# Third block's sparse experts routed and scattered in two halves, with the counts of other tiles taken by products on TensorE

### What does this kernel compute?

```python
def _L2_ffn_ref(inputs, gate_w, w1, w2):
    CAPACITY_FACTOR = 1.25
    tokens = inputs.reshape(-1, D)
    T = tokens.shape[0]
    E = gate_w.shape[0]
    C = int(CAPACITY_FACTOR * T / E)
    logits = tokens @ gate_w.T
    probs = jax.nn.softmax(logits, axis=-1)
    expert_idx = jnp.argmax(probs, axis=-1)
    mask = jax.nn.one_hot(expert_idx, E, dtype=jnp.int32)
    locations = jnp.cumsum(mask, axis=0) - 1
    mask = mask * (locations < C)
    loc_oh = jax.nn.one_hot(locations, C, dtype=probs.dtype)
    sec_mask = mask[:, :, None].astype(probs.dtype) * loc_oh
    combine_weights = probs[:, :, None] * sec_mask
    dispatch = jnp.einsum('tec,td->ecd', sec_mask, tokens)
    h = jax.nn.relu(jnp.einsum('ecd,edh->ech', dispatch, w1))
    expert_out = jnp.einsum('ech,ehd->ecd', h, w2)
    ans = jnp.einsum('tec,ecd->td', combine_weights, expert_out)
    return ans.reshape(orig_shape)
```

### Which lines change?

The third block's experts route in two halves of eight tiles. For each half, the logits, the softmax, the choice and the slots are made on their own, and the scatters of tiles 0 to 7 wait only for the first half's slots. The counts of the earlier tiles are no longer added up on VectorE: they are products with a matrix of ones on TensorE, 8 for the first half and 16 for the second, the triangle's product among them. The logits are read from PSUM by VectorE directly. The clearing of the zero tile goes from VectorE to GpSimd, in two parts; that of the gathered rows (`back`) goes behind the scatters. ScalarE copies all four turned quarters. The next layer's products are spread: two groups, two groups and four groups. The first loads of the next layer's context wait for the logits of the second half, which are the last ones, as before. Below, renamings and the allocation of tiles are left out.

```diff
@@ -2781,16 +2781,48 @@
 
     def pe(self, e, T):
         g, W, E, CAP, HC, free = self.g, self.g.W, self.E, self.CAP, self.HC, dict.fromkeys(range(8))
-        self.start_pe(e, T, free)
-        for q in range(NQ):
-            rows_pe(e, T, g, "f2_r", g.XT, W["f2_gwT"], q, 4 + q, free, [cols(8, q)],
-                    ("f2_logit_dve" if q % 2 else "f2_logit_act", q))
-        for w in T.due(free[0], ("f2_counts", 0)):
-            e.wait_ge(*w)
-        e.matmul(g.PS[:, 0, 0:NT * E], self.upto, self.selh, start=True, stop=False)
-        e.matmul(g.PS[:, 0, 0:NT * E], self.ones, self.beforeh, start=False, stop=True).then_inc(*T.done("f2_located", 0))
-        free[0] = ("f2_place", 0)
-        self.after.pe_products(e, T, free)
+        HT, N = NT // 2, NT // 2 * E
+        fence_before(e, T, self.n)
+
+        def turn(q):
+            cols_pe(e, T, g, 8, g.XN, free, range(4), warm=WARM, qs=(q,))
+            free[q] = ("cols_act", (8, q))
+
+        def logits(h):
+            for w in T.due(free[4 + h], ("cols_act", (8, 2 * h)), ("cols_act", (8, 2 * h + 1))):
+                e.wait_ge(*w)
+            for t in range(HT):
+                at = P * (HT * h + t)
+                k = e.matmul(g.PS[:, 4 + h, E * t:E * t + E], g.XT[:, at:at + P], W["f2_gwT"], start=True, stop=True)
+            k.then_inc(*T.done("rows_out", ("f2_r", h)))
+            free[4 + h] = ("soft_less", (8, h))
+
+        def located(h):
+
+            out, mine = g.PS[:, h, 0:N], self.chosen[:, h, E:E + N]
+            for w in T.due(free[h], ("f2_counts", h), ("f2_upto", 0)):
+                e.wait_ge(*w)
+            e.matmul(out, self.ones, self.chosen[:, h, 0:N], start=True, stop=False)
+            for t in range(HT if h else 0):
+                e.matmul(out.rearrange("p (t e) -> p t e", e=E), self.ones,
+                         spread(self.chosen[:, 0, E * t + E:E * t + 2 * E], [P, HT, E], 1), start=False, stop=False)
+            for d in range(2, HT):
+                e.matmul(g.PS[:, h, E * d:N], self.ones, mine[:, 0:N - E * d], start=False, stop=False)
+            k = e.matmul(out, self.upto, mine, start=False, stop=True)
+            k.then_inc(*T.done("f2_located", h))
+            free[h] = ("f2_place", h)
+
+        turn(0)
+        turn(1)
+        logits(0)
+        self.after.pe_products(e, T, free, range(2))
+        turn(2)
+        located(0)
+        turn(3)
+        logits(1)
+        self.after.pe_products(e, T, free, range(2, 4))
+        located(1)
+        self.after.pe_products(e, T, free, range(4, 8))
         for a in range(self.NST // 4):
             b = 1 + a
             for w in T.due(free[b]):
@@ -2824,13 +2856,13 @@
 
     def act(self, e, T):
         g, E = self.g, self.E
-        self.start_act(e, T)
-        for q in (0, 2):
-            for w in T.due(("rows_out", ("f2_r", q))):
-                e.wait_ge(*w)
-            e.copy(quarter(self.probs, q), four(g.PS[:, 4 + q, 0:4 * E])).then_inc(*T.done("f2_logit_act", q))
-        soft_act(e, T, 8, self.probs)
-        self.after.act_products(e, T)
+        fence_before(e, T, self.n)
+        e.copy(self.upto, g.C["upto"])
+        e.copy(self.ones, g.C["ones"]).then_inc(*T.done("f2_upto", 0))
+        for h in range(2):
+            cols_act(e, T, g, 8, g.XT, range(4), qs=(2 * h, 2 * h + 1))
+            soft_act(e, T, (8, h), self.probs[:, NT // 2 * h:NT // 2 * h + NT // 2, :])
+            self.after.act_products(e, T, (range(2), range(2, 8))[h])
         for a in (0, 2, 4):
             for w in T.due(("f2_turned", a)):
                 e.wait_ge(*w)
@@ -2844,14 +2876,20 @@
 
     def pool(self, e, T):
         g, t = self.g, self.g.t
-        self.start_pool(e, T)
-        e.memset(self.back, 0.0).then_inc(*T.done("f2_cleared", 0))
+        fence_before(e, T, self.n)
+        z = self.NSLOT // P * D // 2
+        e.memset(self.zero[:, 0:z], 0.0)
+        self.begin_pool(e, T, 0)
+        e.memset(self.zero[:, z:2 * z], 0.0).then_inc(*T.done("f2_zero", 0))
+        for q in range(1, NQ):
+            self.begin_pool(e, T, q)
         at = self.slot.bitcast(mybir.dt.uint32)
-        for w in T.due(("f2_slot", 0), ("f2_slots_in", "zero")):
-            e.wait_ge(*w)
         for i in range(NT):
+            for w in T.due(("f2_slot", i // (NT // 2)), ("normed", (8, i // 4)), ("f2_slots_in", "zero")):
+                e.wait_ge(*w)
             e.indirect_dma_start(t["slots_in"][:, :], bass.IndirectOffsetOnAxis(ap=at[:, i:i + 1], axis=0), g.XN[:, i, :], None,
                                  bounds_check=self.NSLOT - 1, oob_is_err=False).then_inc(*T.done("f2_scattered", i, 16))
+        e.memset(self.back, 0.0).then_inc(*T.done("f2_cleared", 0))
         self.after.pool_early(e, T)
         for w in T.due(("f2_stored0", self.E - 2), ("f2_stored1", self.E - 1), ("f2_cleared", 0)):
             e.wait_ge(*w)
@@ -2869,73 +2907,112 @@
     def dve_add(self, e, T, t):
 
         g = self.g
-        for w in T.due((f"f2_gathered{t // 4}", t // 4 * 4 + 3), ("f2_gates", 0)):
+        for w in T.due((f"f2_gathered{t // 4}", t // 4 * 4 + 3), ("f2_gates", 1)):
             e.wait_ge(*w)
         e.scalar_tensor_tensor(out=g.X[:, t, :], in0=self.back[:, t, :], scalar=self.gate[:, t:t + 1], in1=g.X[:, t, :],
                                op0=ALU.mult, op1=ALU.add).then_inc(*T.step())
 
     def dve(self, e, T):
         g, E, CAP, NSLOT = self.g, self.E, self.CAP, self.NSLOT
-        probs, sel, work = self.probs, self.sel, self.work
-        self.start_dve(e, T)
-        e.memset(self.zero, 0.0).then_inc(*T.done("f2_zero", 0))
-        for q in (1, 3):
-            for w in T.due(("rows_out", ("f2_r", q))):
-                e.wait_ge(*w)
...
-        soft_dve(e, T, 8, probs, E, self.soft)
-        e.tensor_copy(work, probs).then_inc(*T.step())
-        pick_dve(e, T, g, sel, work, NT, E, 1, self.room)
-        e.tensor_copy(self.selh, sel.rearrange("p t e -> p (t e)"))
-        before, other = self.before
-        e.memset(before[:, 0:1, :], 0.0).then_inc(*T.step())
-        e.tensor_copy(before[:, 1:NT, :], sel[:, 0:NT - 1, :]).then_inc(*T.step())
-        d = 1
-        while d < NT:
+        HT, N = NT // 2, NT // 2 * E
+        wide = [P, HT, E]
+
+        def half(ap, h):
+            return ap[:, HT * h:HT * h + HT]
+
+        def stats(q):
+            norm_stats_dve(e, T, 8, q, g.X, 1e-5, g.small)
+
+        def apply(q):
+            norm_apply_dve(e, T, 8, q, g.XN, g.X, g.small)
+
+        def less(h):
+            x, soft = g.PS[:, 4 + h, 0:N].rearrange("p (t e) -> p t e", e=E), half(self.soft, h)
+            for w in T.due(("rows_out", ("f2_r", h))):
+                e.wait_ge(*w)
+            e.tensor_reduce(soft, x, AXX, ALU.max).then_inc(*T.step())
             for w in T.due(T.prev()):
                 e.wait_ge(*w)
-            e.tensor_copy(other[:, 0:d, :], before[:, 0:d, :]).then_inc(*T.step())
-            e.tensor_tensor(other[:, d:NT, :], before[:, d:NT, :], before[:, 0:NT - d, :], ALU.add).then_inc(*T.step())
-            before, other, d = other, before, 2 * d
-        for w in T.due(T.prev()):
...
-            e.wait_ge(*w)
-        e.tensor_reduce(self.gate, probs, AXX, ALU.add).then_inc(*T.done("f2_gates", 0))
+            e.tensor_tensor(half(self.probs, h), x, spread(soft, wide, 2), ALU.subtract).then_inc(*T.done("soft_less", (8, h)))
+
+        def choose(h):
+            probs, soft, sel, key = (half(x, h) for x in (self.probs, self.soft, self.sel, self.key))
+            top, first = half(self.top, h), half(self.first, h)
+            for w in T.due(("soft_exp", (8, h))):
+                e.wait_ge(*w)
+            e.tensor_reduce(soft, probs, AXX, ALU.add).then_inc(*T.step())
+            for w in T.due(T.prev()):
+                e.wait_ge(*w)
+            e.reciprocal(soft, soft).then_inc(*T.step())
+            for w in T.due(T.prev()):
+                e.wait_ge(*w)
+            e.tensor_tensor(probs, probs, spread(soft, wide, 2), ALU.mult).then_inc(*T.step())
+            for w in T.due(T.prev()):
+                e.wait_ge(*w)
+            e.tensor_reduce(top, probs, AXX, ALU.max).then_inc(*T.step())
+            for w in T.due(T.prev()):
+                e.wait_ge(*w)
+            e.tensor_tensor(key, probs, spread(top, wide, 2), ALU.is_equal).then_inc(*T.step())
+            for w in T.due(T.prev()):
+                e.wait_ge(*w)
+            e.tensor_tensor(key, key, spread(g.C["ramp"][:, 0:E], wide, 1), ALU.mult).then_inc(*T.step())
+            for w in T.due(T.prev()):
+                e.wait_ge(*w)
+            e.tensor_reduce(first, key, AXX, ALU.max).then_inc(*T.step())
+            for w in T.due(T.prev()):
+                e.wait_ge(*w)
+            e.tensor_tensor(sel, key, spread(first, wide, 2), ALU.is_equal).then_inc(*T.step())
+            for w in T.due(T.prev()):
+                e.wait_ge(*w)
```

(96 more changed lines are left out.)

### What does the profiler show before the change?

How to read it: one execution, slowest core, us unless ns; L and a number is a source line. 1 busy time by engine, 2 the same in 40 slices (tenths; PEclk the granted TensorE clock), 3 DMA queues, 4 the chain that set the end, 5 groups by cost and what they waited for, 6 DMA issues and landing times.

```text
span 2071.0 us, 50593 instructions
## 1 busy us (share of the span) xinstructions
PE 1750.5 (85%) x20216; PEld 1179.8 (57%) x20216; DVE 1345.5 (65%) x3579; ACT 1045.4 (50%) x2706; POOL 905.2 (44%) x1086
## 2 busy tenths in 40 slices
PE   6678999999988789998878789999999996457596
PEld 4323556666654556654556666676776774135386
DVE  6799996576665555455681277666867776667422
ACT  5445664488764742233612356666666662125153
POOL 2243454556651524221513242226758666433533
PEclk9878999999999999999878999999999998766588
DMA  8000000100008100044033301100010000040197
GB/s 359 1 1 0 0 1 1 77 5 5 5 7 344 66 3 0 1 174 174 4 111 100 99 20 42 31 12 21 11 27 17 10 11 1 13 175 8 57 299 232
DMA packets 60428, 130.68 MB, mean 63 GB/s; under 512 B 16713, under 2 KB 38940, under 8 KB 54560
## 3 DMA queue, kind: packets, MB, share of 16 engines
q1 hardware_dynamic: 56896, 121.32, 16.4%
q0 software_dynamic: 3296, 6.12, 0.9%
HBM read 107.97 MB, written 20.12 MB: 62 GB/s over the span
## 4 chain that ended last, share of the span: by engine, by line
PE 53%; DVE 18%; issue 14%; ACT 8%; DMA 3%; POOL 2%; SPq 2%; POOLq 1%; DVEq 0%; ACTq 0%
PE PS L3245 4%; PE PS L2516 4%; PE PS L424 3%; PE PS L3292 3%; PE PS L3277 2%; PE PS L3276 2%; PE PS L3234 2%; PE PS L460 2%; PE PS L2316 2%; PE PS L1521 2%; PE PS L4243 2%; PE PS L4252 2%; PE PS L1082 1%; DVE arena L253 1%; PE PS L3284 1%
## 5 line engine op out<-in xcount | busy, mean ns | idle before, releaser
L321 POOL TENSOR_TENSOR arena<-arena 128x4 f32<-128x4 f32 (+3 forms) x109 | 118.9, 1091 | 382.7 <-DVE arena L264 259.9
L1655 POOL TENSOR_TENSOR arena<-arena 128x128 f32<-128x128 f32 x448 | 164.7, 405 | 51.9 <-PE PS L1703 16.3
L3360 ACT ACTIVATE arena<-PS,arena 128x289 f32<-128x289 f32 x256 | 127.8, 504 | 73.0 <-DVE arena L3474 69.9
L3474 DVE TENSOR_REDUCE arena<-PS 128x1 f32<-128x289 f32 x256 | 113.6, 455 | 71.9 <-PE PS L3245 67.3
L3245 PE MATMUL PS<-arena 128*128 128x289 f32 x512 | 150.6, 417 | 10.5 <-ACT arena L3360 7.6
L1258 POOL TENSOR_TENSOR arena<-arena 128x512 f32<-128x512 f32 x64 | 85.1, 1330 | 109.5 <-DVE arena L1403 109.5
L1610 ACT COPY arena<-PS 32x128 f32<-32x128 f32 x384 | 99.8, 260 | 20.5 <-PE PS L1511 16.5
L3245 PEld LDWEIGHTS PS<-arena 128*128 128x128 f32 x512 | 87.4, 191 | 34.6 <-ACT arena L3360 16.5
L3203 POOL TENSOR_TENSOR arena<-arena 128x1024 f32<-128x1024 f32 x14 | 33.0, 2359 | 159.8 <-ACT arena L3351 159.8
L3488 DVE TENSOR_TENSOR arena<-PS,arena 128x580 f32<-128x580 f32 x128 | 97.6, 762 | 4.4
L368 PE MATMUL PS<-arena 128*128 128x512 f32 x166 | 89.9, 677 | 9.5 <-DVEq L4559 8.7
(11 more groups left out here) (463 smaller groups left out, 4765.0 us busy)
## 6 DMA issues: line engine op xcount, KB each, us to landing
arena<-in_ctx SPq DMA_DIRECT2D x32, 1091.0 KB
arena<-in_f_w SPq DMA_DIRECT2D x39, 514.0 KB
arena<-in_ctx SPq DMA_DIRECT2D x16, 834.0 KB, 23.5
lists<-arena SPq DMA_DIRECT2D x8, 1040.0 KB, 12.1
arena<-in_f_w SPq DMA_DIRECT2D x32, 256.0 KB
arena<-in_ctx SPq DMA_DIRECT2D x16, 512.0 KB
arena<-in_mid SPq DMA_DIRECT2D x1, 3796.5 KB, 12.4
arena<-in_late SPq DMA_DIRECT2D x1, 3204.0 KB, 11.1
```

The lines of the kernel that those rows point to most:

```text
L321: e.tensor_tensor(x, x, half.broadcast_to(list(x.shape)), ALU.pow).then_inc(*T.done("norm_root", tag))
L1655: k = e.tensor_tensor(dst[:, b], spread(src[:, b, :], [P, HG, S], 1), spread(self.g.C["headmask"], [P, HG, S], 2), ALU.mult)
L3360: e.activation(self.weights(n, k, 0, UL), PS[:, self.score_bank(n, k), 0:UL], ACT.Exp, bias=self.st[:, h, k:k + 1], accum_out=self.st[:, h ...
L3474: e.tensor_reduce(self.st[:, n % 2, k:k + 1], PS[:, self.score_bank(n, k), 0:UL], AXX, ALU.max, negate=True).then_inc(*T.done("k3_least", ...
```

### How fast was the old version?

| | |
|---|---|
| time, median of 3 runs | 2063.73 us (2059.68 to 2071.89) |
| the profiled execution, its own time | 2072.85 us |
| its span in the profile | 2071.0 us |
| mean granted TensorE clock | 0.908 of full speed |
| busy: TensorE, VectorE, ScalarE, GpSimd | 85%, 65%, 50%, 44% |
| chain that ended last, by engine | TensorE 53%, VectorE 18%, issue 14%, ScalarE 8%, DMA 3%, GpSimd 2% |

### What was predicted before the run?

One chain was taken to bound the stage: VectorE's slots, sixteen GpSimd scatters, reload, TensorE's turns. Scatters ending ten us earlier, less some 0.5 us at the warming products, gave 9.5 us gain: 2054 us, range 2048 to 2061 us.

### Did it help?

The kernel needs nearly the same time, 0.43% less.

| | before | after |
|---|---|---|
| time, median of 11 runs each | 2065.35 us (2055.07 to 2073.47) | 2055.21 us (2048.35 to 2060.86) |
| ratio after to before | | 0.9957, 95% interval 0.9943 to 0.9972 |
| span of the profiled execution | 2071.0 us | 2053.4 us |
| mean granted TensorE clock in it | 0.908 | 0.917 |

The change made the kernel faster by 0.43%, which is 8.9 us of the median before (5.8 to 11.8 us by the interval).

The account below looks back on a forecast made before the run.

Parts of the forecast that it names:

- The chain is slots, sixteen scatters, reload, turns: Routing stage of the experts: slots at 1082.22 us, sixteen scatters 20.4 us, reload 7.18 us, TensorE's turns from 1112.2 us.
- The first scatter starts ten microseconds earlier: GpSimd's first scatter, after the first half's slots: at about 1073.3 us instead of 1083.31 us.
- the sum: Ahead of the first scatter: softmax to 1065 us, choice and slots 5 us, two quarters 2 us, product under 1 us.
- The second half's slots are ready in time: Between the halves' scatters: second half's slots ready near 1082 us, eight scatters last to 1083.5 us, so no gap.
- The clearing goes to GpSimd and the store of zeros is no limit: Zero tile ahead of the scatters: cleared on GpSimd, done near 1060 us, so the store of zeros does not limit.
- TensorE's warming products: Ahead of the reloaded rows' turns: 14.59 us long, ending near 1103 us about when rows arrive, giving back some 0.5 us.
- The slower outcome that it feared: Scatters and experts: context loads stretch scatters by 7 us, lower TensorE clock costs 5 us: 2066 us; slower chance 0.05.
- The gain passes on to the end: After the stage: the 9.5 us gain reaches the kernel's end, since the experts after it are one chain.

### Why was the prediction right?

The main cause of the measured outcome is that the first eight of sixteen GpSimd scatters now run while the second half is being routed. With the two halves kept and all scatters waiting for the second half's slots, the kernel took 2057.70 us against 2061.48 us of the kernel before, ratio 0.9991 over all runs (0.9970 to 1.0012), and the stage, from its first statistics operation to the issue of the last store of the experts' results, 117.8 us, against 118.3 us before and 108.9 us with the change. The change as a whole measured 0.9957 (0.9943 to 0.9972), 8.9 us; 2054 us were forecast, 9.5 us below the 2063.73 us then known of the kernel before, and 2055.21 us measured.

- *The chain is slots, sixteen scatters, reload, turns.* Right. The scatters start 1.28 us apart both before and after (1.5 us after the first one), and the sixteen took 19.4 us from first to last start in both, though VectorE and TensorE route the second half beside them after the change. The Trainium skill has in "DMA: Bandwidth & Descriptors", section "SWDGE vs HWDGE vs iDMA", that GpSimd computes the descriptors of indirect DMAs in software and that only one such queue is allocated. What the traces show of it is that GpSimd was busy for 0.97 us with each scatter and that they went one at a time, 1.28 us apart.
- *The first scatter starts ten microseconds earlier, about 17.5 us after the start of the stage.* This step missed: in the profiled execution it was 19.5 us, 8.1 us earlier than before and not ten. The operations on VectorE and their order were as forecast; what was mis-sized is the wait for the first half's counts on TensorE. Its queue held two groups of the next layer's products, a warming product and a turn ahead of them, 6.6 us from first start to last end at the half clock (0.50 granted). With the same queue at the full clock (1.00 granted) they took 3.5 us in the kernel with four warming products fewer, TensorE waited for VectorE, and the first scatter started at 17.7 us, close to the sum. So the sum left out the queue ahead of the counts, which costs nothing at the full clock and 1.8 us at the half clock. With the products and the warming product moved behind the counts the first scatter also started at 17.7 us, with the clock at half there (0.50). But the reload (39.9 us) then came no sooner than with the unmoved queue at the full clock (39.4 us), because the second half's slots came late for the ninth scatter.
- *The second half's slots are ready in time, so the scatters run without a gap.* Right: ready at 1087.1 us, needed at 1088.98 us.
- *The clearing goes to GpSimd and the store of zeros is no limit.* Right. That the clearing lay on VectorE's chain before, as the prediction listed it, was not: it ran under the logits. With clearing and counts moved and the routing left in one piece, the first scatter started only 0.9 us earlier, and the time was the same (1.0009, 0.9991 to 1.0028).
- *TensorE's warming products, which run ahead of the turns of the reloaded rows, give back 0.5 us of the gain.* Wrong in sign. The forecast took them to end about when the rows arrive and to cost some 0.5 us. They ended 1.1 us before the rows, and this shorter idle time (3.1 us before) left the clock at full speed, so the twenty turn records took 2.40 us in place of 3.94 us. With ten warming products in place of fourteen the idle time was 3.7 us and the turns took 4.07 us. The Trainium skill says in "TensorE: Matmul & The Clock Gate", Part 1, that the half rate is the default to which idle time returns the array; the trace before the change agrees: 1.00 granted up to 1112 us, through an idle time of 3.1 us, then 0.72 in the next 2 us and 0.50 in the 2 us after them, while the turns ran.
- *The slower outcome that it feared: context loads beside the scatters stretch them by a third, and a lower clock into the experts.* Neither came. After the change the loads were issued from 1080.0 to 1082.5 us, between the first scatters, which stayed 1.28 us apart; and the granted clock was 1.00 from the turns on into the experts.
- The two misses nearly cancel: 1.9 us lost ahead of the first scatter (8.1 instead of 10), 2 us gained at the turns (1.5 gained in place of 0.5 lost). That is why a forecast of 9.5 us for the stage met 9.4 us, and so close a match is luck.
- *The gain passes on to the end.* Right as far as the timed runs show: 8.9 us against 9.4 us in the stage. Two single profiles could not have shown it, as they differ by 17.6 us, of which 11.6 us lie in the last block and belong to one execution.

Not tried: other sizes of the halves, four quarters, or fewer scatters. What holds the stage now is still sixteen times 1.28 us on GpSimd, started by the first part's slots.

### What carries over to other kernels?

When a serial issuer (here sixteen indirect DMAs of 1.28 us on GpSimd) follows a long preparation, the gain of cutting the preparation in two is the difference between the old and the new first issue, as long as the second part is ready before the first part's issues end; work merely taken off the preparing engine may be worth nothing where that engine was waiting anyway, and the rows of the engine it waits for tell which. Count what stands in TensorE's queue ahead of such a hand-over at both clock levels (here nothing was lost at the full one and 1.8 us at the half one), and look at the idle time that a shift in time leaves before the next dense stretch. Compare stages from their own first instruction, and distrust the difference of two whole profiles where it exceeds that of the stage.

### What did the runs show of the hardware?

The granted clock did not follow the code alone. The same instructions on TensorE, from the start of the stage to the first counts, met a fall to half speed in two profiled executions, about 10 us (the changed kernel) and 12 us (all scatters waiting for both halves) after the start, and not in a third (ten warming products). In stretches of 2 us from the start of the stage, the changed kernel (it falls at the end of the first line's stretch), and then the one with ten warming products:

```profile
1067.07:1069.07 2.00, 2.00 (x17) 1.97 (x18) 0.80 (x8) 0.00 (x0) 1.48 (x2) 0.97 0.91 301
1069.07:1071.07 2.00, 2.00 (x10) 2.00 (x11) 1.92 (x8) 0.41 (x2) 0.00 (x0) 0.50 1.04 389
```
```profile
1065.77:1067.77 2.00, 2.00 (x17) 1.97 (x18) 0.81 (x8) 0.00 (x0) 1.48 (x2) 1.00 0.81 284
1067.77:1069.77 2.00, 2.00 (x17) 1.88 (x17) 1.92 (x8) 1.02 (x3) 0.00 (x0) 1.00 1.04 387
```

TensorE was fully busy in all four stretches; in the two before them it had been busy for 1.6 and 1.3 of 2 us in both kernels. So in the changed kernel the fall came inside a busy stretch, with no idle time of TensorE longer than 0.91 us in the 8 us before it, unlike the fall behind the idle time ahead of the turns. It cost 1.8 us at the first scatter; the one 2 us later cost 0.1 us at the first half's slots. What made it come in one execution and not in another is open. The Trainium skill notes in "TensorE: Matmul & The Clock Gate", Part 1, that the point at which the array reaches the full clock at kernel start varies from run to run of one kernel; here a fall in the middle of a kernel came at different times, or not at all, over the same instructions.
